# Where the two splits of the second query/key pair stand among the attention steps

### Which function is being tuned?

```python
qkv = einsum('bse,fe->bsf', x, w_in)          # q, k, v; 16 heads of 16
scores = q k^T / sqrt(16) + slope * distance  # valid within the window
o = softmax(scores) v                         # then w_out
x = layernorm(x + o w_out^T)                  # "x1" below
ft, it = sigmoid(x w^T + c u^T + b)  # one w, u, b each; gt with tanh
c = ft * c + it * gt                          # over the 16 sequences
h = tanh(x wo^T + c_final uo^T + bo)
out = layernorm(x + h)
```

### What does the change do?

Both lists, ScalarE's and VectorE's, are changed at one place each. The split of part 3 is moved from behind slot 13 to directly behind the split of part 2. On ScalarE it now stands ahead of the copy of the maxima's row (`max_row`) and the exponentials of that slot; on VectorE ahead of the maxima of that slot. TensorE's, GpSimd's and the DMA queue's lists are as they were.

```diff
@@ ScalarE, iteration(t)
                 v_out(t, 0, A0)
                 attend(12)
                 v_out(t, 1, A1)
-                if n1: qk_hi(t + 1, 2, B0)
+                if n1:
+                    qk_hi(t + 1, 2, B0)
+                    qk_hi(t + 1, 3, B1)
                 max_row(t, 2, A0)
                 attend(13)
-                if n1: qk_hi(t + 1, 3, B1)
                 ctx_out(t, 0, A1)
                 if p2:
                     x1_hi(t - 2, 0, B0)
@@ VectorE, iteration(t)
                 attend(12)
-                if n1: qk_lo(t + 1, 2, B0)
+                if n1:
+                    qk_lo(t + 1, 2, B0)
+                    qk_lo(t + 1, 3, B1)
                 attend(13)
-                if n1: qk_lo(t + 1, 3, B1)
                 if p1: normalise(t - 1, 3, A0)
                 if p2:
                     x1_lo(t - 2, 0, B0)
```

### What did one profiled run look like?

One profiled execution on the slowest core, in us unless ns is written; L12 is line 12 of the kernel. 1 busy time (PEld: TensorE's weight loads), 2 busy tenths in 40 slices (PEclk: granted clock), 3 DMA queues, 4 the chain that ended last, 5 costly groups with the idle time before them and its releaser, 6 DMA issues. The chain is left out here.

```text
span 986.6 us, 25985 instructions
## 1 busy us (share of the span) xinstructions
PE 907.6 (92%) x9492; PEld 748.0 (76%) x9492; DVE 703.4 (71%) x2789; ACT 575.7 (58%) x1168; POOL 411.1 (42%) x688
## 2 busy tenths in 40 slices
PE   3587879999999999999999999999999999898994
PEld 2365668878788888888888888888788877677884
DVE  4656576878787878777777878787878773346785
ACT  4354555565656565656575757565656565335776
POOL 3433433354444444444444445353535352201443
PEclk9577889999999999999999999999999999998998
DMA  7644444545454445444444444454545410202673
GB/s 239 161 129 122 124 140 134 150 131 145 137 142 140 136 145 138 145 134 147 128 151 128 150 128 148 128 150 126 151 107 151 125 40 23 86 22 73 186 217 124
DMA packets 92462, 130.29 MB, mean 132 GB/s; under 512 B 12336, under 2 KB 46768, under 8 KB 92336
## 3 DMA queue, kind: packets, MB, share of 16 engines
q1 hardware_dynamic: 91672, 127.85, 44.0%
q10 hardware_dynamic: 664, 0.79, 0.3%
HBM read 78.00 MB, written 49.28 MB: 129 GB/s over the span
## 5 line engine op out<-in xcount | busy, mean ns | idle before, releaser
L750 DVE CUSTOM_DVE_ANT_0 bank<-bank,mask 128x256 f32<-128x256 f32 (+1 forms) x1024 | 369.2, 422 | 136.3 <-PE bank L1005 134.6
L493 ACT ACTIVATE Pt<-bank 128x512 f32<-128x512 f32 (+1 forms) x512 | 248.5, 537 | 196.4 <-PE bank L1026 196.3
L391 POOL TENSOR_SCALAR_AFFINE_SELECT Pt<-Pt 128x512 f32<-128x512 f32 x256 | 170.9, 668 | 392.7 <-ACT Pt L493 392.7
L1005 PE MATMUL bank<-Ks,Qs 59*128 59x256 f32 (+1 forms) x1024 | 147.6, 318 | 41.9 <-DVE max_q L750 32.2
L1005 PEld LDWEIGHTS bank<-Ks,Qs 59*128 59x128 f32 x1024 | 107.4, 191 | 83.2 <-DVE max_q L750 43.4
L393 POOL TENSOR_SCALAR_AFFINE_SELECT Pt<-Pt 128x384 f32<-128x384 f32 x256 | 145.6, 569 | 0.0
L750 DVE DVE_READ_ACCUMULATOR2_ANT max_q<- 128x1 f32 x1024 | 144.1, 141 | 0.1
L1040 PE MATMUL bank<-Pt,Vp 128*32 128x256 f32 (+1 forms) x2048 | 129.1, 373 | 0.0
L986 PE MATMUL bank<-x1T,Wg 64*128 64x512 f32 x960 | 127.9, 398 | 0.8 <-DVE o_tok L764 0.8
L986 PE MATMUL bank<-cT,Ug 64*128 64x512 f32 x960 | 125.7, 393 | 0.0
L1026 PE MATMUL bank<-Qs,Ks 60*128 60x256 f32 (+1 forms) x1024 | 112.4, 272 | 3.3 <-DMA Qs<-max_rows 2.9
(11 more groups left out here) (113 smaller groups left out, 1335.8 us busy)
## 6 DMA issues: line engine op xcount, KB each, us to landing
parts_dram<-qk_parts SPq DMA_DIRECT2D x124, 256.0 KB
Qs<-parts_dram SPq DMA_DIRECT2D x126, 128.0 KB, 2.6
Ks<-parts_dram SPq DMA_DIRECT2D x126, 128.0 KB, 2.8
xt_raw<-in_xt SPq DMA_DIRECT2D x16, 512.0 KB, 4.5
x_res<-in_x SPq DMA_DIRECT2D x16, 512.0 KB, 3.9
result<-Pt SPq DMA_DIRECT2D x16, 512.0 KB, 3.1
Qs<-parts_dram SPq DMA_DIRECT2D x126, 64.0 KB, 2.7
Ks<-parts_dram SPq DMA_DIRECT2D x126, 64.0 KB, 2.7
```

Of the source, the lines that this page charges most:

```text
L391: gp.affine_select(out=p4[:, :, 0:128], in_=p4[:, :, 0:128], compare_op=ALU.is_ge, fill=0.0, base=0, pattern=[[0, 4], [1, 128]], channel_m ...
L493: sc.activation(probabilities(g, 2 * pair + odd)[:, S * a:S * a + n], SC[odd][:, 0:n], ACT.Exp).then_inc(exp_done, 1)
L750: ins = ve.tensor_tensor_reduce(out=raw, in0=raw, in1=mask[:, keys], scale=1.0, scalar=MASKED, op0=ALU.add, op1=ALU.max, accum_out=max_q[: ...
L1005: ins = te.matmul(MX[odd][:, 256 * (n % 2):256 * (n % 2) + 256][:, keys], Qs[rows, 2 * g + pair, n * WIN:(n + 1) * WIN], Ks[rows, 2 * g + ...
```

### What were the times without the change?

| quantity | value |
|---|---|
| time, median of 3 runs | 989.53 us (986.7 to 992.01) |
| time of the profiled execution | 988.64 us |
| its span | 986.6 us |
| granted TensorE clock, mean | 0.958 of full |
| PE (TensorE matmul) busy | 907.6 us, 92% |
| DVE (VectorE) busy | 703.4 us, 71% |
| ACT (ScalarE) busy | 575.7 us, 58% |
| POOL (GpSimd) busy | 411.1 us, 42% |
| PE weight loads of L1005 (raw scores), idle before them | 83.2 us, of which 43.4 us until a DVE maximum (L750) |

### What was predicted before the run?

The prediction took TensorE as the bound where the change acts: 13 x 0.33 = 4.3 us off, less some 0.5 us for sequences 0 and 1, gives 989.5 - 3.8 = 985.7 us, range 982.5 to 990.0.

### Faster or slower?

Change in run time: -0.32%.

The kernel after takes 985.68 us (median of 20 runs, 983.42 to 991.95), the kernel before 989.43 us in runs beside it (986.7 to 992.95). The ratio, estimated from the single runs, is 0.9968, with a 95% interval of 0.9954 to 0.9982: some 3.2 us faster (1.8 to 4.6). The two medians lie a little further apart, 3.75 us; the text goes by the ratio.

What follows compares the result with a forecast made beforehand.

Steps and rivals of the forecast that it cites:

- The bound: Sequence 8: TensorE sets the pace, its one gap 0.34 us at the second x1 transpose, until VectorE's split frees bank B1.
- What is moved: VectorE, sequence 8: the fourth part's low split ends near 459.8 us instead of 461.24, so the x1 transpose wait goes entirely.
- What is paid: Slot 13's maxima end about 0.6 us later, near 461.35 us; slot 14's raw scores begin at 461.54, 0.2 us to spare.
- The second margin: Sequence 8: x1 splits still end at 463.31 us, just ahead of the gates' input half, which moves to about 463.5.
- Whether it lasts: At slot 15 VectorE waits 1.08 us for TensorE, so TensorE's earlier start should be kept.
- The sum: 13 x 0.33 = 4.3 us off, less some 0.5 us for sequences 0 and 1: 989.5 - 3.8 = 985.7 us.
- The other side: Rival, slot 14: TensorE waits for late maxima, 0.3 us more than saved in each of 13 sequences, 993.5 us.

### Why was the prediction right?

The kernel got faster by 3.2 us of 989.4 (ratio 0.9968, 0.9954 to 0.9982) because TensorE no longer stands still at the second x1 transpose of 13 sequences. The time and this mechanism came as forecast; two terms of the sum and one margin were off in size. That transpose overwrites the bank B1 that holds the fourth query/key part, and had to wait until VectorE had taken the part's low half from it. The trace of before has 13 such waits, 4.3 us together, that of after none.

- **The bound.** The prediction took TensorE as the engine that sets the pace there, with one gap, the wait for bank B1. That held, but for two short stops in which it waits for nothing that the profile shows, 0.20 us before the context transpose and 0.17 before the raw scores; both are there before and after. With VectorE's split put one step later still, behind the normalisation of the context, this one wait grew by 11.4 us and the kernel by 12.2 us. The Trainium skill, Perfetto Trace Analysis, section Optimization Strategy, has the same order of reading: find the gaps of the engine in question, find what ends them, and let that start sooner. This case's trace agrees: the gap was 0.34 us of about 49.9 us in a sequence, on an engine that was 92% busy.
- **What is moved.** In sequence 8 the moved low split was said to end at about 459.8 us instead of 461.24, which is 1.55 us after the transpose of the third row of maxima. Measured were 1.50 us. The low split has to have ScalarE's copy first: with ScalarE's half of the change alone nothing was won (ratio 0.9993, 0.9981 to 1.0005), and with VectorE's half alone the kernel took 1008.9 us, as VectorE stood still 1.53 us until the copy and the maxima came too late for TensorE.
- **What is paid.** The maxima of slot 13 end later, and the prediction gave them 0.2 us to spare before TensorE's next raw scores. In the trace of after they have 0.25 us in sequence 8. The second margin, that of the x1 splits before the gates' input half, was put at about 0.2 us as well and measured 0.05 us, as the weight loads, which need the splits, begin some 0.2 us ahead of the matmul from whose start it had been reckoned. It was missed once in the loop, in sequence 13, for 0.35 us, and at the same place in the kernel that has the change from sequence 2 on. This step was off in size, with little harm; by these margins an advance of TensorE by 0.1 us more would have met this wait in sequence 8.
- **Whether it lasts.** TensorE's lead was said to be kept since VectorE waits for TensorE two slots later. That wait went from 1.08 to 0.81 us, and the distance from one sequence to the next from 49.8-49.9 to mostly 49.5 us.
- **The sum.** 13 x 0.33 = 4.3 us off, less 0.5 us for sequences 0 and 1, gave 985.7 us; measured 985.68, or 3.2 us off by the ratio where 3.8 were forecast. The closeness is partly luck, as both terms were off in the profiled executions. In sequences 0 and 1 TensorE waits 0.58 and 0.48 us more for the late maxima at slot 14, 1.1 us together and twice the forecast. This doesn't show in the total of that execution, because it is 1.81 us ahead before any moved split starts, nor in the times: with the change kept out of these two sequences the kernel took 984.94 us (ratio 0.9964, 0.9951 to 0.9977), which can't be told from the change whole. The loop, where 4.3 us of waits went, got only 2.7 us shorter in the profiled execution. What it gave back, 1.6 us, is mostly a longer wait for the transfer of a row of maxima (1.8 us against 0.4), at the second group of heads, whose row isn't moved. The kernel with the change from sequence 2 on has 0.7 us there, and the one with ScalarE's half 0.3 us between the same bounds, so its size differs from one execution or order to the next; that the change causes it isn't shown.
- **The other side.** That the late maxima would hold TensorE longer than the bank had, which gave 993.5 us, didn't come about in the 13 sequences, with the copy moved too. With VectorE's half alone it did: raw scores waited 0.94 us for the maxima in the sequence looked at, and the kernel took 1008.9 us.

### What carries over to other kernels?

An engine that is 92% busy can still have a small gap in each period. In this kernel the engine paid about one to one when the gap was made longer (11.4 us of wait, 12.2 us of time), and the gap's releaser was a bank that another engine empties late by its own program order. The place for that emptying is ahead of work that has time to spare, and it has to be moved together with all that it waits for: VectorE's half of the change alone cost 2%, ScalarE's half alone brought nothing, both brought 0.3%. Before such a move, list the next waits of the bound engine with what each has to spare, measured at its weight loads and not at its matmuls, and do so for the first sequences too, where the work between differs. Here 0.25 and 0.05 us were left in sequence 8, which bounds what a further move of this kind can bring, and in sequence 0 TensorE waited 0.45 us for these maxima already before the change. Larger waits stay as they were: those for the maxima are 25.3 us between 100 and 830 us before and 25.5 after.

### What did the runs show of the hardware?

In the opening of the kernel a delay cost more than in the loop. With VectorE's half of the change alone, TensorE waits at slot 14 of sequences 0 and 1 for 3.7 us more than before (2.11 us against 0.45, and 2.07 us against none), and the first x1 transpose, in sequence 2, comes 7.5 us later (168.5 against 161.0 us). In the loop 0.94 us of such a wait, less 0.07 us saved at the x1 transpose, made a sequence 1.00 us longer.

The granted TensorE clock shows where more goes. Three stretches of that kernel and then of the kernel before: all up to the first x1 transpose; a part of it, from the transpose of the fourth row of maxima of sequence 1 to that of the first row of sequence 2, where neither list is changed; and 160 to 800 us (columns: stretch, its us, busy time and count of PE, PEld, DVE, ACT and POOL, granted clock, DMA share, GB/s):

```profile
0.00:168.40 168.40, 122.57 (x1013) 91.96 (x1014) 98.30 (x422) 76.52 (x149) 63.80 (x102) 0.76 0.52 147
124.70:142.00 17.30, 14.70 (x135) 11.93 (x134) 10.34 (x45) 7.61 (x16) 6.13 (x11) 0.66 0.46 134
160.00:800.00 640.00, 625.94 (x7187) 517.59 (x7186) 484.83 (x2030) 387.27 (x801) 286.03 (x476) 1.00 0.48 135
```

```profile
0.00:161.00 161.00, 116.17 (x1013) 87.45 (x1014) 99.11 (x429) 76.36 (x149) 63.70 (x102) 0.80 0.53 154
119.10:135.30 16.20, 13.02 (x135) 10.44 (x134) 10.49 (x47) 7.44 (x16) 6.14 (x11) 0.79 0.56 169
160.00:800.00 640.00, 631.56 (x7344) 523.42 (x7338) 497.85 (x2082) 395.75 (x819) 291.74 (x486) 1.00 0.47 137
```

In the opening, where TensorE waits often, its granted clock is a mix of the two levels (1.2 and 2.4 GHz): 0.80 of full speed before, and 0.76 with the added waits, where the same 1013 matmuls are 6.4 us longer under way. In the unchanged stretch behind the added wait of sequence 1, the same 135 matmuls take 1.1 us longer at 0.66 than at 0.79, though TensorE waits no longer for the maxima there (3.5 us against 3.9). The other four kernels have 0.78 or 0.79 and 16.2 to 16.4 us in that stretch. From 160 us on the clock is at 1.00 in both kernels. How the 7.5 us divide between waits and clock isn't isolated: up to the first x1 transpose the waits for the maxima grow by 2.6 us in all (27.2 to 29.8), less than the 3.7 us at the two places, so other waits shrank where the work is slower. These are single executions, but 7.5 us and the 13 us of the loop agree with the 20.4 us that the times show.
